# Signed steps of ScalarE for one side of a histogram, and one rank of a sort moved into the dense pass

### What is the reference?

```python
row = src; col = dst                       # edges
q, k, v = (layernorm(x) @ W + b)           # 8 heads
s = einsum('ehd,ehd->eh', q[row], k[col])
p = exp(s - segment_max(s, row)[row])
attn = p / segment_sum(p, row)[row]
x = x + segment_sum(attn * v[col], row) @ Wo + bo
x = x + ffn(layernorm(x))                  # for the top half of the nodes
```

### What was edited?

VectorE no longer writes the 128-wide one-hot rows. In their place ScalarE writes, for each column of edges, the sign of (high part - (node row + 0.5)), which is -1 or +1 in 128 places; the products then add up differences of counts, and one more product at the end, with a fixed 128 x 128 matrix built before the loop, turns them into counts. Each step of TensorE waits for both engines. ScalarE's bias copies now stand behind this loop. The second rank of the sort moves from ahead of the dense pass into it, and the borders of the pass's parts move.

```diff
-        cuts = [1, 6, 11, 16, LOOPS - 1]
+        cuts = [1, 2, 7, 12, 17]
 # ScalarE, ahead of the copies of the biases
+            act.wait_ge(node_ready, 1)
+            with act.Fori(0, EC // 4) as i:
+                for k in range(4):
+                    act.wait_ge(hist_free, i * 4 + k + 1)
+                    act.activation(oh_hi[:, k, :], below[0:EP, :], ACT.Sign, bias=part_a[:, ds(i * 4 + k, 1)],
+                                   scale=-1.0).then_inc(hist_hi, 1)
+            act.wait_ge(hist_done, 1)
+            act.activation(steps_of[:, :], sort_ps[0][:, 0:TH], ACT.Copy).then_inc(hist_sums, 1)
 # TensorE
                     pe.wait_ge(hist_oh, i * 4 + k + 1)
+                    pe.wait_ge(hist_hi, i * 4 + k + 1)
...
+            pe.wait_ge(hist_sums, 1)
+            pe.matmul(sort_ps[1][:, 0:TH], to_count[:, 0, :], steps_of[:, :], start=True, stop=True)\
+              .then_inc(hist_done, 1)
...
-            rank_sums(1, P)
...
-            d_loop(cuts[0], cuts[1])
-            rank_sums(2, P)
-            d_loop(cuts[1], cuts[2])
-            rank_sums(3, P)
-            d_loop(cuts[2], cuts[3])
+            for k in range(1, 4):
+                d_loop(cuts[k - 1], cuts[k])
+                rank_sums(k, P)
+            d_loop(cuts[3], cuts[4])
 # VectorE
+            dve.tensor_scalar(below[:, :], iota[:, 0:P], 0.5, None, ALU.add)
+            dve.tensor_scalar(to_count[:, 0, :], iota[:, 0:P], -1.0, part[:, 0:1], ALU.add, ALU.is_equal)
+            dve.tensor_scalar(to_count[:, 1, :], iota[:, 0:P], part[:, 0:1], -0.5, ALU.is_equal, ALU.mult)
+            dve.tensor_scalar(cvals[:, 6:7], part[:, 0:1], P - 1.0, -0.5, ALU.is_equal, ALU.mult)
+            dve.drain().then_inc(node_ready, 1)
...
-                    dve.tensor_scalar(oh_hi[:, k, :], iota[0:EP, 0:P], part_a[:, ds(i * 4 + k, 1)], None, ALU.is_equal)
                     dve.tensor_scalar(oh_lo[:, k, :], iota[0:EP, 0:TH], part_b[:, ds(i * 4 + k, 1)], None,
                                       ALU.is_equal).then_inc(hist_oh, 1)
-            dve.wait_ge(hist_done, 1)
+            dve.wait_ge(hist_done, 2)
...
-            dve.wait_ge(list_in, 16)
-            rank_pass(1, P)
...
-            d_loop(cuts[0], cuts[1])
-            dve.wait_ge(list_in, 32)
-            rank_pass(2, P)
...
+            for k in range(1, 4):
+                d_loop(cuts[k - 1], cuts[k])
+                dve.wait_ge(list_in, 16 * k)
+                rank_pass(k, P)
+            d_loop(cuts[3], cuts[4])
```

More of the change, by code:

```diff
@@ L102, in gnn_ffn_kernel @@
         digits = sb("digits", [P, 16])
+        below = sb("below", [P, P], f16)
         bits = sb("bits", [P, 16])
@@ L119, in gnn_ffn_kernel @@
         chosen = sb("chosen", [P, FC], i32)
-        SPACE = 37900
+        SPACE = 38080
         space = sb("space", [P, SPACE])
@@ L169, in gnn_ffn_kernel @@
         hist_t = early(EP, 4, EC)
+        steps_of = early(P, TH)
+        to_count = early(P, 2, P)
         first_end, taken["early"] = taken["early"], held
@@ L368, in gnn_ffn_kernel @@
         hist_oh = sem("hist_oh")
+        node_ready = sem("node_ready")
+        hist_hi = sem("hist_hi")
         hist_free = sem("hist_free")
+        hist_sums = sem("hist_sums")
         hist_done = sem("hist_done")
@@ L1072, in _ @@
                       start=True, stop=True).then_inc(j_ps, 1)
-            d_loop(cuts[3], LOOPS)
+            d_loop(cuts[4], LOOPS)
             d_slot(LOOPS, 0)
@@ L1471, in _ @@
             dve.tensor_scalar(part_b[:, :], part_b[:, :], -1.0, None, ALU.add)
+            dve.tensor_scalar(below[:, :], iota[:, 0:P], 0.5, None, ALU.add)
[3 more added lines that the diff above has]
+            dve.drain().then_inc(node_ready, 1)
+            dve.scalar_tensor_tensor(to_count[:, 0, :], to_count[:, 0, :], 0.5, to_count[:, 1, :], ALU.mult, ALU.add)
+            dve.drain()
+            dve.tensor_tensor(to_count[:, 0, 0:1], to_count[:, 0, 0:1], cvals[:, 6:7], ALU.add)
             dve.drain()
@@ L1475, in _ @@
                     dve.wait_ge(hist_free, i * 4 + k + 1)
-                    dve.tensor_scalar(oh_hi[:, k, :], iota[0:EP, 0:P], part_a[:, ds(i * 4 + k, 1)], None, ALU.is_equal)
                     dve.tensor_scalar(oh_lo[:, k, :], iota[0:EP, 0:TH], part_b[:, ds(i * 4 + k, 1)], None,
                                       ALU.is_equal).then_inc(hist_oh, 1)
-            dve.wait_ge(hist_done, 1)
+            dve.wait_ge(hist_done, 2)
             dve.wait_ge(consts, 2)
-            dve.tensor_copy(cnt_n[:, 0:T + 1], sort_ps[0][:, 0:T + 1])
+            dve.tensor_copy(cnt_n[:, 0:T + 1], sort_ps[1][:, 0:T + 1])
             dve.drain()
```

### Where does the old version spend its time?

The page is one execution under the profiler, slowest core; times in us unless marked ns, Lnnn a source line. Parts: engine busy times, 40 slices in busy tenths (PEclk is TensorE's granted clock), DMA queues, the critical chain, the costliest instruction groups (busy, mean ns, idle before and its releaser), DMA issues.

```text
span 3404.9 us, 51973 instructions
## 1 busy us (share of the span) xinstructions
PE 2708.8 (80%) x13592; PEld 1646.7 (48%) x13592; DVE 2211.5 (65%) x7164; ACT 1546.6 (45%) x2993; POOL 1670.3 (49%) x1929
## 2 busy tenths in 40 slices
PE   0688477786868488888988887117999999999998
PEld 0122365564656244444444443014666666666666
DVE  7999798898888165565655654473555555555554
ACT  0000487585868244444444443004555555555553
POOL 2677471573720364555545554105555555555553
PEclk9766699897989799999999998558999999999999
DMA  1100276474756111111111110001111111111111
GB/s 59 32 1 3 95 242 237 155 238 168 236 177 227 57 40 35 47 38 43 42 37 44 38 34 17 30 0 37 49 50 48 49 49 50 48 48 47 49 50 38
DMA packets 155518, 253.76 MB, mean 75 GB/s; under 512 B 59392, under 2 KB 112196, under 8 KB 155466
## 3 DMA queue, kind: packets, MB, share of 16 engines
q1 hardware_dynamic: 87208, 158.45, 13.5%
q0 software_dynamic: 63840, 91.29, 10.1%
q10 hardware_dynamic: 4418, 3.42, 0.3%
HBM read 113.60 MB, written 162.11 MB: 81 GB/s over the span
## 4 chain that ended last, share of the span: by engine, by line
PE 62%; issue 10%; DVE 10%; ACT 9%; POOL 6%; DVEq 2%; POOLq 1%; DMA 0%; ACTq 0%; SPq 0%
PE half L1198 23%; PE half L1104 9%; PE half L1100 8%; PE sort_ps L1198 7%; PE half L1033 4%; POOL list L581 4%; ACT space L794 3%; PE sort_ps L1117 2%; PE half L1102 2%; ACT space L769 2%; PE sort_ps L1115 1%; DVE space L1552 1%; DVE space L1523 1%; PE tp_ps L1207 1%; ACT space L876 1%
## 5 line engine op out<-in xcount | busy, mean ns | idle before, releaser
L581 POOL DMA_INDIRECT list<-pay_blk,idx_blk x440 | 475.1, 1080 | 192.0 <-issue 98.6
L1033 PE MATMUL half<-wvoe,space 128*128 128x258 f32 x1564 | 444.6, 411 | 129.0 <-ACT space L783 95.3
L1198 PE MATMUL half<-w2s,space 128*128 128x256 f16 x4704 | 536.7, 273 | 0.0
L1198 PEld LDWEIGHTS half<-w2s,space 128*128 128x128 f16 x4704 | 460.3, 98 | 62.4
L1100 PE MATMUL half<-wqkv,space 128*128 128x512 f32 (+1 forms) x652 | 321.4, 577 | 105.5 <-ACT space L841 105.0
L1033 PEld LDWEIGHTS half<-wvoe,space 128*128 128x128 f32 x1564 | 284.7, 203 | 202.2 <-DVE space L1546 87.2
L848 ACT ACTIVATE space<-half 128x512 f32<-128x512 f32 x324 | 170.2, 525 | 451.8 <-PE half L1104 451.8
L1104 PE MATMUL half<-wqkv,space 128*128 128x512 f32 (+1 forms) x652 | 334.0, 596 | 0.0
L695 POOL DMA_INDIRECT out<-space x196 | 195.3, 997 | 226.6 <-DVE space L2112 181.8
L1198 PE MATMUL half<-space,w1s 128*128 128x512 f16 x1176 | 275.2, 384 | 6.6 <-DVE space L2092 3.9
L623 POOL DMA_INDIRECT space<-hx_t,space x224 | 232.8, 1039 | 89.2 <-issue 89.2
(11 more groups left out here) (489 smaller groups left out, 5059.4 us busy)
## 6 DMA issues: line engine op xcount, KB each, us to landing
hx_t<-space SPq DMA_DIRECT2D x78, 650.0 KB
space<-in_x SPq DMA_DIRECT2D x78, 640.0 KB
out<-space SPq DMA_DIRECT2D x78, 640.0 KB
list<-pay_blk,idx_blk POOLq DMA_INDIRECT x440
out<-space POOLq DMA_INDIRECT x308, 2.4
space<-hx_t,space POOLq DMA_INDIRECT x224, 2.8
space<-out,space POOLq DMA_INDIRECT x196, 2.8
space<-norm_t,space POOLq DMA_INDIRECT x196, 2.4
```

The costliest lines, as they stand in the source:

```text
L581: pool.indirect_dma_start(lists[k % 2], IDX(ap=idx_blk[0:n, u, c:c + 1], axis=0), pay_blk[0:n, u, c:c + 1], None, bounds_check=list_end, o ...
L1033: pe.matmul(ps, ht[:, u, k, c * P:(c + 1) * P], wvoe[:, c, :], start=(c == 0), stop=False)
L1198: last_ = pe.matmul(ps, lhs(a), rhs(b), start=(n == 0), stop=(n == len(steps) - 1))
```

### How fast was the old version?

| what | value |
|---|---|
| median of 3 runs | 3407.77 us (3401.25 to 3419.76) |
| the profiled execution's own time | 3406.62 us |
| its span in the profile | 3404.9 us |
| busy: PE, DVE, ACT, POOL | 80%, 65%, 45%, 49% of the span |
| the histogram's stretch, 118 to 334 us: busy PE, DVE, ACT | 194.77, 215.57, 3.39 us of 216 |
| granted TensorE clock in that stretch | 0.67 |
| part of the dense pass, 440 to 600 us: busy PE, DVE, ACT | 119.50, 142.40, 125.49 us of 160 |

### What was expected?

The prediction took VectorE to pace the histogram and be fullest in the dense pass. It summed -41 us (loop), +6 (setup and closing) and -5 (rank) to -40 us, 3368 us, with a range of 3338 to 3398.

### What happened to the run time?

The kernel now needs 1.5% less time.

| what | before | changed |
|---|---|---|
| median, in the comparison | 3411.52 us (3401.25 to 3419.76, 4 runs) | 3362.97 us (3360.28 to 3364.67, 4 runs) |
| span of the profiled execution | 3404.9 us | 3358.6 us |
| start of the first to start of the last of the histogram's 500 products | 118.1 to 333.6 us | 119.4 to 278.3 us |
| dense pass, VectorE's first statistics to the last store | 373.77 to 1128.1 us | 294.12 to 1078.1 us |

The ratio is 0.9849, with a 95% interval of 0.9828 to 0.9869: 1.5% faster.

The account below looks back on a forecast made before the run.

Parts of the forecast that it names:

- VectorE sets the old pace: Histogram loop: VectorE has next to no idle time over 216 us for 500 steps, 0.432 us a step.
- A step falls from 0.432 to 0.35 us, worth 41 us: Histogram loop: without the 128-wide row VectorE keeps one 348 ns operation a step; 500 steps save 41 us.
- ScalarE takes 300 to 350 ns: Histogram loop: estimate for ScalarE's 128-wide row with bias from a tile and two semaphores; its copy took 261 ns.
- Setup and closing, 6 us: Around the histogram loop: some seven small operations ahead, a copy, an f32 product and hand-overs after, together about 6 us.
- The rank's 25 us come back nearly all, with a credit of 5 us: Second rank, moved into the dense pass where VectorE is fullest: nearly all 25 us return; 5 us credited for wait and slack.
- All this lies on the path to the dense pass's end: Histogram to dense pass: every term counts in full up to the dense pass's end, and later stages follow; sum -40 us.
- the wait of 1.89 us for the list: VectorE's wait ahead of the second rank, at 341.47 us: counted as saved within the 5 us credit.
- The other side, 3413 us, if TensorE or the buffers pace the loop already: Histogram loop: TensorE's 450 ns products or four buffers already pace it; no 41 us gain, 6 us added, about 3413 us.

### Why was the prediction right in its sum, and where its steps missed?

The forecast was 3368 us, in a range of 3338 to 3398; measured were 3362.97 us. The kernel got faster because VectorE, which had to write two one-hot rows for each of the histogram's 500 steps, writes one, and because the second rank of the sort no longer stands between the histogram and the dense pass, waiting for its list. The 500 products took 158.9 us instead of 215.5, and the dense pass ended 50 us earlier.

- *VectorE sets the old pace.* Right, and shown: with the products cut to half their columns the loop of the kernel before took 214.9 us, though the granted clock stood at 0.50, the lower level. VectorE had next to no idle time in either, and TensorE began to load within 70 ns of the end of VectorE's row in 408 of the 500 steps.
- *A step falls from 0.432 to 0.35 us, worth 41 us.* That VectorE's relief brings the gain was right; the term was too small, and its reason was wrong: a step took 0.318 us, worth 56.6 us. I had taken the mean duration of VectorE's remaining operation, 348 ns, as its cost, knowing that neighbours overlap. It doesn't set the new pace; unhindered, one started 0.23 us after another. TensorE's own loop sets it: products 0.22 us apart, and 0.59 us across the border of two turns of four steps, where TensorE handles the branch. That makes 1.25 of the 1.27 us that a turn took, and in only 92 of 500 steps did TensorE begin right behind VectorE's row. With a row of 32 instead of 128 on ScalarE nothing changed (159.3 us). With ten buffers and ten steps a turn the loop fell to 145.2 us, where ScalarE is full, and with both edits to 131.5 us, 50 turns of TensorE at 2.63 us. That the border and not the number of buffers counted is read from these traces; ten buffers with turns of four steps weren't tried.
- *TensorE's clock* had no term in the sum. The granted clock was 0.99 in most of the new loop and 0.68 in the old one. The changed loop's second turn, at 0.50, took 1.47 us; 125 of these would take 184 us, an estimate, so some 25 of the 56.6 us would not have come at the lower level.
- *ScalarE takes 300 to 350 ns.* An operation of ScalarE lasted 386 ns in the median, above the range, but one followed another each 0.291 us when nothing held it, below it. The Trainium skill, "ScalarE: Activation LUTs", section "What ACT_TABLE_LOAD costs", gives about 280 ns plus 0.833 ns a column for an operation with a bias from a tile, which makes an estimate of 387 ns for 128 columns and 307 for 32. The traces agree for one operation alone (medians of 386 and 317 ns); the loop is priced by the distance of starts.
- *Setup and closing, 6 us.* 2.5 us: 1.3 ahead of the loop, 1.2 up to the copy of the counts. Another 1.2 us arose between that copy and the dense pass.
- *The rank's 25 us come back nearly all, with a credit of 5 us.* This step failed. Ahead of the dense pass 26.9 us went, and the dense pass grew by 29.7, with its parts' other borders: no credit, but a cost of some 3 us. With the rank moved and nothing else the dense pass began 26.6 us earlier and lasted 36.9 us longer, and the kernel took 3417.66 us beside 3411.78, a ratio of 1.0013 (1.0002 to 1.0025). VectorE spends the same 25 us inside, and TensorE stops for 13 and 10 us meanwhile, as TensorE's timeline of the changed kernel shows:

```profile
373.35 1.14 PE L1052 MATMUL half<-wvoe,space 128*128 128x258 f32 x4
...
387.73 0.61 PE L990 MATMUL sort_ps<-space,ones 128*128 128x17 f32 x2 [13.13 <-DVEq L1359]
388.18 0.59 PE L991 MATMUL sort_ps<-space,before 128*128 128x16 f32 x2
388.61 2.07 PE L1052 MATMUL half<-wvoe,space 128*128 128x258 f32 x4
...
406.41 2.09 PE L1052 MATMUL half<-wvoe,space 128*128 128x258 f32 x4 [10.35 <-DVE space L1569]
```

  Four products took 1.14 us ahead of the pause and 2.07 to 2.09 us after each. The windows around them (granted clock third from the end) show 1.00 ahead and 0.51 and 0.50 after, 2.4 and 1.2 GHz; how much of the 3 us this makes wasn't separated:

```profile
364.00:375.00 11.00, 9.81 (x55) 7.32 (x53) 8.80 (x42) 9.08 (x22) 0.00 (x0) 1.00 0.74 246
388.00:393.00 5.00, 5.00 (x17) 3.88 (x18) 3.92 (x10) 0.00 (x0) 0.00 (x0) 0.51 0.02 3
406.00:411.00 5.00, 3.74 (x8) 2.50 (x9) 4.08 (x13) 5.00 (x12) 3.47 (x6) 0.50 0.31 124
```

- *All this lies on the path to the dense pass's end.* True only of both parts together, which the prediction didn't see. It read the wait of 1.89 us for the list as a saving of 1.89 us; it was the sign that GpSimd's scatter ends just behind the old histogram. GpSimd reads the list back at 338.35 us in the kernel before and at 333.61 us in the changed one, whose counts are copied 54.0 us earlier:

```profile
338.35 0.61 POOL L594 DMA_DIRECT2D space<-list  x1 [1.89 <-DMA list<-pay_blk,idx_blk]
```

```profile
333.61 0.61 POOL L600 DMA_DIRECT2D space<-list  x1 [5.15 <-DMA list<-pay_blk,idx_blk]
```

  With the new histogram and the rank left where it was, VectorE waited 46.88 us for the list, and the kernel took 3400.36 us beside 3411.78, a ratio of 0.9969 (0.9954 to 0.9985). The rank's move is worth nothing as work; it lets the dense pass start at 294.1 us while the scatter still runs, and the rank, at 377.5 us, finds its list without a wait.
- *The other side, 3413 us, if TensorE or the buffers pace the loop already.* It didn't come: VectorE paced the old loop, and TensorE does so only after the change.

So the sum of -40 us came near the measured -48.6 partly by luck, by misses of opposite sign: 16 us too little for the loop, and 8 us too much for the rank.

### What carries over to other kernels?

Where two chains meet, a short wait says that they are nearly equal, not that the wait is all there is to lose: ahead of shortening one chain, look when the other ends, and move the meeting point behind work that needs neither. Price a step of a loop by the distance between starts, since durations overlap, and do so for every engine in it, with the border of two turns of its own loop. That border counts as idle time in the profile, and the wait printed beside it can name an engine that was done long before; products that come in groups as long as a turn give it away. An edit that changes two things, here buffers and steps a turn, says which one counted only together with its trace.

### What did the runs show of the hardware that was not expected?

In the changed kernel the border of two turns cost TensorE some 0.37 us: 0.59 us from product to product instead of 0.22. In it stands a compare-and-branch of 208 ns; ScalarE's and VectorE's, in the same loop, took 45 and 56 ns.

GpSimd's indirect scatter slowed down beside the densest rows of VectorE. Groups of GpSimd from 130 to 250 us, in the changed kernel and then with ten buffers, ten steps a turn and the row of 32 on ScalarE:

```profile
L587 POOL DMA_INDIRECT list<-pay_blk,idx_blk x68 | 82.9, 1219 | 31.0 <-issue 15.5 <-POOL pay_blk L583 15.5
```

```profile
L587 POOL DMA_INDIRECT list<-pay_blk,idx_blk x46 | 93.6, 2036 | 21.3 <-POOL pay_blk L583 10.9 <-issue 10.4
```

One issue took 2036 ns instead of 1219 beside a step of 0.263 us instead of 0.318, and the list was read back at 367.6 us instead of 333.6; with ten buffers, ten steps a turn and the full row, at 0.291 us a step, it took 1294 ns. VectorE's idle time alone doesn't order these: in the kernel before it had next to none either, with every other row 128 wide, and an issue took 1303 ns. The late list is the 20.1 us wait in the dense pass, by which the fastest loop lost its gain. The Trainium skill, "SBUF — State Buffer", section "SBUF: two separate sides", says that GpSimd cannot write a DMA's descriptors while VectorE runs an operation in a mode that takes the port pair that both share. The slowest case agrees in direction; that these rows run in such a mode, and that the port is the cause here, wasn't tried.
